# Router logits of a perceiver block as four plain fp32 products on four column tiles

## What was changed

The products are plain fp32. Chunk c's weights stand in the first 8 of 32 columns (the other 24 are zero), on the array's columns 32c to 32c + 31, and the moving operand is `xf`, the whole fp32 transpose that the convolution reads too. The four chunks land on four groups of 32 partitions. ScalarE copies 128 rows in place of 16, TensorE transposes pieces of 128 by 128 in place of 16 by 128, and VectorE's reduction adds four numbers in place of two. GpSimd clears the padded weights and copies into them, in place of a copy and a subtraction. The product waits for all four pieces of `xf`.

```diff
-        wr = at(175.6875, "wr", [P, C, 2, E], F32R)
+        wr = at(174, "wr", [P, C, QB])
...
-        score_rows = at(168.25, "score_rows", [2 * E, T])
+        score_rows = at(168.25, "score_rows", [P, T])
...
-            pool.tensor_copy(wr[:, :, 0, :], wr_raw).then_inc(wr_high, 1)
-            pool.wait_ge(wr_high, 1)
-            pool.tensor_tensor(wr[:, :, 1, :], wr_raw, wr[:, :, 0, :].bitcast(F32), ALU.subtract).then_inc(wr_ready, 1)
+            pool.memset(wr[:], 0.0).then_inc(wr_cleared, 1)
+            pool.wait_ge(wr_cleared, 1)
+            pool.tensor_copy(wr[:, :, 0:E], wr_raw).then_inc(wr_ready, 1)
...
-                    act.copy(score_rows[:], bank[0:2 * E, 4, :]).then_inc(rows_ready, 1)
+                    act.copy(score_rows[:], bank[:, 4, :]).then_inc(rows_ready, 1)
...
-                halves = bank[:, 5, 0:TT * 2 * E].rearrange("p (t s e) -> p t e s", t=TT, s=2)
-                dve.reduce_sum(logits[:], halves, AX.X).then_inc(route_step, 1)
+                chunks = bank[:, 5, :].rearrange("p (t c e) -> p t e c", t=TT, c=C)
+                dve.reduce_sum(logits[:], chunks[:, :, 0:E, :], AX.X).then_inc(route_step, 1)
...
-                pe.wait_ge(xf_ready, 1)
-                pe.wait_ge(xl_ready, 5 * TT)
+                pe.wait_ge(xf_ready, TT)
                 pe.wait_ge(wr_ready, 1)
                 for c in range(C):
-                    both = wr[:, c].rearrange("p s e -> p (s e)")
-                    pe.matmul(bank[0:2 * E, 4, :], both, xT[0][:, c, :], start=(c == 0), stop=False)
-                    ins = pe.matmul(bank[0:2 * E, 4, :], both, xT[1][:, c, :], start=False, stop=(c == C - 1))
+                    ins = pe.matmul(bank[c * QB:(c + 1) * QB, 4, :], wr[:, c, :], xf[:, c, PAD:PAD + T], start=True, stop=True,
+                                    tile_position=(0, c * QB))
                 ins.then_inc(route_psum, 1)
...
-                        ins = pe.transpose(bank[:, 5, 2 * E * t:2 * E * (t + 1)], score_rows[:, t * P:(t + 1) * P],
-                                           ident[0:2 * E, 0:2 * E])
+                        ins = pe.transpose(bank[:, 5, t * P:(t + 1) * P], score_rows[:, t * P:(t + 1) * P], ident[:])
```

More of the change, by code:

```diff
@@ L295, in perceiver_block @@
         qb_step = sem("qb_step")
-        wr_high = sem("wr_high")
+        wr_cleared = sem("wr_cleared")
         wr_ready = sem("wr_ready")
```

## What the kernel has to compute

```python
scores = jax.nn.sigmoid(x @ Wr)                 # x (512, 512), Wr (512, 8)
_, idx = lax.top_k(scores + router_bias, 2)
w = jnp.take_along_axis(scores, idx, axis=-1)
w = w / (jnp.sum(w, axis=-1, keepdims=True) + 1e-09)
cw = jnp.zeros((T, E)).at[jnp.arange(T)[:, None], idx].add(w)
...
routed = jnp.einsum('te,teh->th', cw[:, :4], mlp_out)   # four MLP experts
routed = routed + (cw[:, 4:5] + cw[:, 6:7]) * x + cw[:, 7:8] * relu(x)
out = x + routed + conv(x)
```

## Where the time went without the edit

| | |
|---|---|
| time, median of 3 runs | 531.51 us |
| the profiled execution's own time | 530.95 us |
| its span in the trace | 529.1 us |
| TensorE (PE) busy | 524.3 us, 99% of the span |
| VectorE (DVE) busy | 362.2 us, 68% |
| ScalarE (ACT) busy | 243.7 us, 46% |
| GpSimd (POOL) busy | 198.4 us, 38% |
| chain that ended last, TensorE's share | 97% |
| TensorE clock granted | 9 of tenths or more in all 40 slices |

### One profiled run, no edit

The page is one execution under the profiler, slowest core; times in us unless marked ns, Lnnn a source line. Parts: engine busy times, 40 slices in busy tenths (PEclk is TensorE's granted clock), DMA queues, the critical chain, the costliest instruction groups (busy, mean ns, idle before and its releaser), DMA issues.

```text
span 529.1 us, 6966 instructions
## 1 busy us (share of the span) xinstructions
PE 524.3 (99%) x2542; PEld 436.5 (82%) x2542; DVE 362.2 (68%) x624; ACT 243.7 (46%) x392; POOL 198.4 (38%) x130
## 2 busy tenths in 40 slices
PE   9999999999999999999999999999999999999997
PEld 8888888888888888888888888888888878988886
DVE  5573666866668776556878554999967368548747
ACT  5743434745445454444535454657455332552210
POOL 3727050331211312233144442447439939900000
PEclk9999999999999999999999999999999999999999
DMA  8811222332422233422322211243330403300002
GB/s 297 321 60 61 80 97 102 111 129 81 159 81 79 81 118 123 157 82 81 141 96 80 81 56 65 79 160 119 119 121 1 159 2 123 117 1 0 2 0 79
DMA packets 15153, 51.60 MB, mean 98 GB/s; under 512 B 1808, under 2 KB 2320, under 8 KB 14480
## 3 DMA queue, kind: packets, MB, share of 16 engines
q1 hardware_dynamic: 14976, 51.03, 27.0%
q10 hardware_dynamic: 144, 0.13, 0.1%
HBM read 50.11 MB, written 1.05 MB: 97 GB/s over the span
## 4 chain that ended last, share of the span: by engine, by line
PE 97%; DVE 1%; ACT 1%; issue 0%; POOL 0%; POOLq 0%
PE bank L1405 27%; PE bank L1520 11%; PE bank L1531 11%; PE bank L1533 11%; PE bank L1521 11%; PE bank L1522 11%; PE bank L1532 11%; PE bank L1395 1%; PE bank L1452 1%; PE bank L1416 1%; PE bank L1668 1%; PE bank L1430 1%; DVE xT_l L911 0%; PE bank L1787 0%; ACT xn L651 0%; DVE stats L895 0%
## 5 line engine op out<-in xcount | busy, mean ns | idle before, releaser
L556 POOL TENSOR_TENSOR cn_l<-raw_n,cn_h 128x1024 fp32r<-128x1024 f32 x32 | 77.7, 2427 | 197.9 <-ACT cn_h L717 197.9
L735 ACT COPY ring<-bank 128x512 f32<-128x512 f32 x64 | 37.7, 589 | 148.3 <-PE bank L1522 148.0
L1030 DVE TENSOR_TENSOR top<-top,bank 128x512 f32<-128x512 f32 x60 | 41.1, 686 | 88.5 <-ACT ring L735 88.5
L1520 PE MATMUL bank<-qk_h,ct_h 128*128 128x512 f32 x256 | 99.6, 389 | 0.0
L1522 PE MATMUL bank<-qk_h,ct_l 128*128 128x512 f32 x256 | 99.6, 389 | 0.0
L1521 PE MATMUL bank<-qk_l,ct_h 128*128 128x512 f32 x256 | 99.6, 389 | 0.0
L1531 PE MATMUL bank<-ph,cn_h 128*128 128x512 f32 x256 | 99.6, 389 | 0.0
L1532 PE MATMUL bank<-pl,cn_h 128*128 128x512 f32 x256 | 99.6, 389 | 0.0
L1533 PE MATMUL bank<-ph,cn_l 128*128 128x512 f32 x256 | 99.6, 389 | 0.0
L1533 PEld LDWEIGHTS bank<-ph,cn_l 128*128 128x128 f32 x256 | 48.1, 188 | 10.1
L1522 PEld LDWEIGHTS bank<-qk_h,ct_l 128*128 128x128 f32 x256 | 48.1, 188 | 10.0
(11 more groups left out here) (248 smaller groups left out, 855.5 us busy)
## 6 DMA issues: line engine op xcount, KB each, us to landing
raw_t<-ctx_t SPq DMA_DIRECT2D x32, 512.0 KB, 4.2
raw_n<-ctx_n SPq DMA_DIRECT2D x32, 512.0 KB, 3.3
piece_raw<-pieces SPq DMA_DIRECT2D x12, 512.0 KB, 3.3
xs<-x SPq DMA_DIRECT2D x4, 256.0 KB, 5.5
wq_raw<-wq_t SPq DMA_DIRECT2D x4, 256.0 KB, 6.2
wk_raw<-wk_in SPq DMA_DIRECT2D x1, 1024.0 KB, 8.1
w_k_raw<-wqkv_in SPq DMA_DIRECT2D x1, 1024.0 KB, 7.4
w_out_raw<-wout_in SPq DMA_DIRECT2D x1, 1024.0 KB, 5.5
```

The costliest lines, as they stand in the source:

```text
L556: pool.tensor_tensor(cn[p % CNB][1][:], raw_n[p % 2][:], cn[p % CNB][0][:].bitcast(F32), ALU.subtract).then_inc(cnl_ready, 1)
L1030: dve.tensor_tensor(top[:], top[:], bank[:, S_BANKS[i % 2], :], ALU.max).then_inc(max_done, 1)
L1520: pe.matmul(bank[:, dst, :], ct[i // 2 % 2][0][:, c, keys], qk[0][:, c, :], start=(c == 0), stop=False)
```

## A guess before measuring

TensorE was taken to bound the changed stretch. The router's product saves 1.2 us (1.85 us to about 0.65 us), the transposes give back 0.09 us, net about 1.1 us: 530.4 us, range 529.8 to 531.5.

## On the chip

Change in run time: -0.18%.

The changed kernel takes 530.11 us (median of 13 runs, 529.45 to 530.66), the kernel before 531.14 us (13 runs, 530.47 to 532.03). The ratio is 0.9982 with a 95% interval of 0.9973 to 0.9990, so the change saves between 0.5 and 1.4 us. The profiled execution took 529.9 us, its span is 528.1 us (529.1 before), and the granted clock is 1.0 of full speed in both. In a later set of 14 runs of the kernel before, beside the experiments, one run took 1074.87 us; it is left out of the ratios there, and the median of that set is 530.99 us.

What follows compares the result with a forecast made beforehand.

Steps and rivals of the forecast that it cites:

- TensorE bounds the stretch, so its savings arrive one for one: From before the router's product to the last expert product, TensorE has no idle microsecond, so its savings reach the end whole.
- The four tiles overlap three- to fourfold: Existing 33-column products on four 32-column tiles start every 9.2 ns, where one alone would need 29 ns.
- A 512-column plain fp32 product streams for 0.45 us, so the product costs 0.65 us: Router's product: at 0.87 ns a column, four overlapped streams take 0.45 to 0.57 us, plus 0.1 us; saved 1.2 us.
- the rival: Router: streams do not overlap, wider weight load and transposes show; 1.79 + 0.44 us and up to 0.5 us drains; about 532.0 us.
- Edges of about 0.1 us: Router's product: entering and leaving the tiled layout on TensorE costs 0.1 us, an estimate.
- The transposes give back 0.09 us: Behind the router's product, four transposes grow from 16 to 128 columns, from 0.35 us to about 0.44 us.
- No new wait: ScalarE's copy stays as long, second routing step ends two microseconds before the first down projection needs it, `xf` is ready early.
- the two sides: Whole kernel: faster by over 0.2% given 0.50, within 0.2% given 0.46.

## Review

### Why the prediction was right, and which of its steps missed

**The outcome.** 530.4 us was predicted, with 529.8 to 531.5 us as range; 530.11 us was measured, and 531.14 us for the kernel before. The traces place 0.75 us of the gain in the router, and 0.67 us of that in its product: with its edges it holds TensorE, the engine that sets the kernel's time, for 1.19 us in place of 1.86 us. The main cause is the overlap of four narrow fp32 products on four column tiles of the array. With the four products put on one tile instead (and the copy and transposes behind them narrowed to its 32 rows) the product's stretch (from the start of its first matmul to the start of the next work) went from 1.00 to 3.55 us and the kernel took 532.79 us, 1.8 us more than the kernel before, run beside it, and 2.7 us more than the changed one.

**TensorE bounds the stretch, so its savings arrive one for one: right.** No idle time of TensorE appears in the router's part of either trace, and the lead after the router, 1.0 us, is the lead at the end. In the other direction, with the same four products issued a second time on their tiles the stretch grew by 0.85 us, and that kernel's median was 0.69 us over the changed one's (530.80 and 530.11 us, from two sets of runs).

**The four tiles overlap three- to fourfold: right.** Four products on four tiles took 1.00 us from start to start where four on one tile took 3.55 us, a factor of 3.55. With the 0.15 us taken off both that every stretch has beside its rounds, it is 0.85 us and 3.40 us, fourfold. The section "Measured speedup vs the span model" of the page TensorE: Matmul & The Clock Gate of the Trainium skill has the span of a pack of tiles as the duration of one matmul plus about 4 ns for each further tile; the trace agrees, as far as its steps of 0.01 us show it: a round cost 0.85 us with one, with two and with four products in it.

**A 512-column plain fp32 product streams for 0.45 us, so the product costs 0.65 us: missed.** This is the term that failed. The product cost 1.19 us: 0.85 us of stream and 0.34 us of fixed cost. The prediction took the spacing of whole-array fp32 records in the linear attention, 0.116 us for 132 columns (0.87 ns a column), as the spacing of products. But the linear attention has 16 such products and 32 records, its tiled part 64 products and 128 records, and the router 4 products and 8 records: each plain fp32 product is two records. Two of them at 0.87 ns a column are 0.89 us for 512 columns, within 5% of the 0.85 us measured; with four products fully overlapped and the 0.1 us of edges, that would have made the forecast saving on the product 0.86 us in place of 1.2 us. The counts stood in the rows, and the loops in the code give the number of products; one division would have shown it. The same error hid in the overlap figure, the ratio of 29 ns to 9.2 ns: both are per record, half of what a product takes, so that the factor came out right while the time did not. It also made the rival too cheap: without any overlap the prediction expected about 532.0 us, 0.5 us over the kernel before, and the kernel with one tile took 1.8 us more than the kernel before.

At the granted clock of 1.0, the level of 2.4 GHz, 0.85 us are 2,040 cycles, four for each of the 512 columns; the fp32r products before needed 0.23 us each, a little over one cycle a column. The section "TensorE Precision Notes" of the page FP8 and Floating Point Precision of the Trainium skill says that true fp32 takes four passes through the array; the trace agrees, with 0.85 us for 512 columns.

**Edges of about 0.1 us: missed, 0.34 us.** The 0.1 us to enter and leave the tiled layout was an estimate without a row behind it. Of the 0.34 us, 0.09 us lie ahead of the product (0.21 us from the last 256-column matmul to it, in place of 0.12 us), 0.10 us behind it (0.33 us for the first whole-array matmul, in place of 0.23 us), and 0.15 us are within the stretch. The eight fp32r products before had no such edges that show (0.11 us ahead, 0.24 us behind). The part behind is not special to the tiles: behind the router's transposes, fp32 work without column tiles, the first matmul also held TensorE for 0.34 us before the change and 0.32 us after it. What the edges consist of was not taken apart. The saving on the product was 1.86 - 1.19 = 0.67 us, where 1.2 us was forecast.

**The transposes give back 0.09 us: missed in its sign.** The prediction priced the four wide transposes at 0.44 us by the same fp32 rate. Four transposes of 128 rows took 0.35 us from start to start, as long as the four of 16 rows. The wide ones also start without a pause, 0.23 us behind the last matmul of `gates(2)`, where the narrow ones start 0.32 us behind it. This part became 0.08 us shorter.

**No new wait: right.** VectorE's first reduction went from 0.23 to 0.29 us, and the end of its second step still moved earlier, from 472.88 to 472.13 us. The first down projection, which needs that step, started 1.80 us behind that end (2.07 us before the change). The last copy into `xf`, the whole fp32 transpose that the product now waits for, started at 461.5 us, 5.4 us before the product. VectorE's idle time before its last terms was 0.76 us (0.74 us before).

**Why the total came close all the same: luck in part.** The traces account for 0.75 us in the router, where 1.1 us was forecast. The forecast started from 531.51 us, the median of 3 runs, and the kernel before came out at 531.14 us over 13. The saving was put 0.35 us too high and the start 0.37 us too high, and the two cancel: 531.14 - 0.75 is 530.39 us. The measured difference of the medians, 1.03 us, has an interval of 0.5 to 1.4 us and cannot tell 0.75 from 1.1 us; the traces can, though there is one of each kernel. The gain is 0.18%, with 0.10% to 0.27% as interval, so it also leaves open on which side of 0.2% it lies, and the prediction gave the two sides 0.50 and 0.46. The two spans differ by 1.0 us, about 0.27 us more than the router explains. Of these, 0.25 us stand there at 18.6 us, where four kernels with the same code up to there spread by 0.79 us, in the order in which their first loads landed.

**What stays open.** No run has fp32r products on four tiles, so the runs show what the tiles are worth to the fp32 form, and not what they would be worth to the form before.

### What to carry to other kernels

Before the cost of one operation is read from the spacing of records, divide the number of records by the number of operations that the loops issue: a plain fp32 product was two records here and held TensorE for 0.85 us at 512 columns, 3.7 times an fp32r product. Column tiles pay when that stream is shared: four chunks of a narrow product in one round cost 1.19 us where eight fp32r products in a row cost 1.86 us, and the same fp32 products without tiles cost 3.75 us. A saving of less than a microsecond in half a millisecond is better read from starts in the trace, around the place of the change, than from medians or from the difference of two spans.

### What the runs showed of the hardware beyond that

- Going from whole-array fp32r matmuls into 32-column fp32 products and back cost about 0.09 us ahead and 0.10 to 0.11 us behind, with one tile, two or four in use. The first matmul behind a set of four transposes took 0.09 to 0.11 us longer too, so the part behind is not special to the tiles.
- Transposes whose input has 16, 32 or 64 rows started 0.31 to 0.32 us behind the 512-column matmul ahead of them; those with 128 rows started 0.23 to 0.24 us behind it. Narrowing such a transpose gained nothing: four took 0.35 us at 16 rows, 0.36 at 32, 0.39 at 64 and 0.35 at 128.
- ScalarE's copy out of PSUM took 0.58 us for 16 rows and 0.59 us for 128, both of 512 columns.
